# Vision block on eight cores: all large loads on one queue in a new order, the down product centred before it is scaled, and another order of work

## The diff under test

- ScalarE's queue keeps only the three small loads (the columns, the projection bias twice). Five loads move to SyncE's queue, which now issues all large loads without a wait: x in five pieces instead of four (6, 4, 8, 8 and 8 rows), the norm's row apart from the other two broadcast rows, and the order is that of first use.
- The convolution waits for the piece that holds its own rows.
- At the end of a block `center_down` first writes PSUM sum plus mean times row to a buffer (the convolution's, free by then), which frees the bank and needs no variance; `scale_out` then multiplies by the factor and adds the residual. The scale of the ternary weights goes into the variance, so `coefficients` is gone.
- In the last block the sum over g takes its eighth part by four matmuls of one column more, without the last addition on VectorE.
- The lists of calls of all five engines are ordered anew (some 350 lines of the diff, cut here but for the start of two).

```diff
-        XCH = (10, 18, 26, 34)
+        XCH = (6, 10, 18, 26, 34)
...
-        def last_load(pair):
-            return next(i for i, r in enumerate(XCH) if r >= 2 * GR * (pair + 1) + 2)
+        def last_load(b):
+            first, rows = block_rows(b)
+            return next(i for i, r in enumerate(XCH) if r >= first + rows + 2)
...
 SyncE
-                first = 0
-                for i, last in enumerate(XCH):
-                    sp.dma_start(xpad[:, first:last, :], x[:, first:last, :]).then_inc(S[f"x_in{i}"], 16)
-                    first = last
-                    if i == 0:
-                        sp.dma_start(proj[:], proj_in).then_inc(S["proj_in"], 16)
-                sp.wait_ge(S["wqk_in"], 32)
+                load_x(0)
+                sp.dma_start(proj[:], proj_in).then_inc(S["proj_in"], 16)
+                load_x(1)
+                load_rows(0, 1, "norm_in")
+                load_x(2)
+                sp.dma_start(wqk_n, wqk_in).then_inc(S["wqk_in"], 16)
+                sp.dma_start(w_last, last_in.to_broadcast([P, 3 * D])).then_inc(S["wqk_in"], 16)
+                load_x(3)
+                load_x(4)
+                load_rows(1, 3, "bc_in")
                 sp.dma_start(w1n, w1_in.rearrange("p h n -> p (h n)")).then_inc(S["w12_in"], 16)
                 sp.dma_start(w2n, w2_in.rearrange("p c d -> p (c d)")).then_inc(S["w12_in"], 16)
+                sp.dma_start(wv[:], wv_in).then_inc(S["wvo_in"], 16)
+                sp.dma_start(wo[:], wo_in).then_inc(S["wvo_in"], 16)
...
 TensorE, token_sums(m, i)
-                    if i == 0:
+                    if i == 0 and m < GB_ - 1:
                         pe.wait_ge(S["g_done"], NC * m + 8)
                         pe.wait_ge(S["s1_done"], 7 * m + 7)
                         parts = [s12[:, 0, :]]
+                    elif i == 0:
+                        pe.wait_ge(S["g_done"], NC * m + NC)
+                        pe.wait_ge(S["s1_done"], 7 * m + 6)
+                        parts = [s12[:, 0, :], g[:, (NC - 1) % GB, :]]
...
 TensorE, the list
-                convolve(1, 0)
                 conv_bias()
+                convolve(1, 0)
...
 ScalarE
                     act.dma_start(cols[:], cols_in).then_inc(S["cols_in"], 16)
                     for part in (0, 32):
                         act.dma_start(brow[part:part + 1, :], rows_in_).then_inc(S["rows_in"], 16)
-                    act.dma_start(bc[:], bc_in.to_broadcast([P, 3 * D]).rearrange("p (k d) -> p k d", k=3)).then_inc(S["bc_in"], 16)
-                    act.dma_start(wqk_n, wqk_in).then_inc(S["wqk_in"], 16)
-                    act.dma_start(w_last, last_in.to_broadcast([P, 3 * D])).then_inc(S["wqk_in"], 16)
-                    act.dma_start(wv[:], wv_in).then_inc(S["wvo_in"], 16)
-                    act.dma_start(wo[:], wo_in).then_inc(S["wvo_in"], 16)
...
                 load_constants()
+                bias_columns()
                 diagonal(0)
                 diagonal(1)
-                bias_columns()
...
 VectorE
-                def coefficients(m):
-                    dve.wait_ge(S["rstdF_done"], m + 1)
-                    need(dve, S["fin_done"], T * m)
-                    ts(smF[:, 4, :], smF[:, 3, :], a2c[:], None, ALU.mult)
-                    tt(smF[:, 5, :], smF[:, 3, :], smF[:, 0, :], ALU.mult).then_inc(S["coef_done"], 1)
-
-                def scale_out(m, t):
-                    dve.wait_ge(S["coef_done"], m + 1)
-                    dve.wait_ge(S["f2_done"], NC * m + NC)
-                    dve.wait_ge(S["res_done"], m + 1)
-                    stt(res[m % 2][:, t, :], psM[t // 2][:, (t % 2) * D:(t % 2 + 1) * D], smF[:, 4, t:t + 1], res[m % 2][:, t, :],
-                        ALU.mult, ALU.add).then_inc(S["u_done"], 1)
-
-                def center_out(m, t):
-                    dve.wait_ge(S["u_done"], T * m + t + 1)
-                    stt(res[m % 2][:, t, :], g2w_bc[:], smF[:, 5, t:t + 1], res[m % 2][:, t, :], ALU.mult, ALU.add).then_inc(S["fin_done"], 1)
+                def center_down(m, t):
+                    dve.wait_ge(S["ssum_done"], m + 1)
+                    dve.wait_ge(S["f2_done"], NC * m + NC)
+                    if m:
+                        dve.wait_ge(S["fin_done"], T * (m - 1) + t + 1)
+                    stt(centred[:, t, :], g2w_bc[:], smF[:, 0, t:t + 1], psM[t // 2][:, (t % 2) * D:(t % 2 + 1) * D],
+                        ALU.mult, ALU.add).then_inc(S["u_done"], 1)
+
+                def scale_out(m, t):
+                    dve.wait_ge(S["u_done"], T * m + t + 1)
+                    dve.wait_ge(S["rstdF_done"], m + 1)
+                    dve.wait_ge(S["res_done"], m + 1)
+                    stt(res[m % 2][:, t, :], centred[:, t, :], smF[:, 3, t:t + 1], res[m % 2][:, t, :],
+                        ALU.mult, ALU.add).then_inc(S["fin_done"], 1)
```

More of the change, by code:

```diff
@@ L249, in _, with load_x, load_rows @@
             def _(sp):
-                first = 0
-                for i, last in enumerate(XCH):
-                    sp.dma_start(xpad[:, first:last, :], x[:, first:last, :]).then_inc(S[f"x_in{i}"], 16)
-                    first = last
-                    if i == 0:
-                        sp.dma_start(proj[:], proj_in).then_inc(S["proj_in"], 16)
-                sp.wait_ge(S["wqk_in"], 32)
+                def load_x(i):
+                    first = XCH[i - 1] if i else 0
+                    sp.dma_start(xpad[:, first:XCH[i], :], x[:, first:XCH[i], :]).then_inc(S[f"x_in{i}"], 16)
+                def load_rows(first, last, name):
+                    rows = bc_in[:, first * D:last * D].to_broadcast([P, (last - first) * D])
+                    sp.dma_start(bc[:, first:last, :], rows.rearrange("p (k d) -> p k d", d=D)).then_inc(S[name], 16)
+                load_x(0)
[8 more added lines that the diff above has]
+                load_rows(1, 3, "bc_in")
                 sp.dma_start(w1n, w1_in.rearrange("p h n -> p (h n)")).then_inc(S["w12_in"], 16)
                 sp.dma_start(w2n, w2_in.rearrange("p c d -> p (c d)")).then_inc(S["w12_in"], 16)
+                sp.dma_start(wv[:], wv_in).then_inc(S["wvo_in"], 16)
+                sp.dma_start(wo[:], wo_in).then_inc(S["wvo_in"], 16)
                 for b in range(GB_):
@@ L645, in _ @@
                 up(0, 4)
+                down(0, 0)
+                output_product(1, 0)
                 up(0, 5)
-                output_product(1, 0)
+                up(0, 6)
                 transpose_q(2, 0)
+                output_product(1, 1)
                 transpose_q(2, 1)
-                up(0, 6)
-                output_product(1, 1)
-                down(0, 0)
+                up(0, 7)
                 down(0, 1)
-                up(0, 7)
                 attend(2, 0)
@@ L716, in _ @@
                 transpose_x2(3, 1)
+                down(2, 4)
                 token_sums(2, 0)
-                down(2, 4)
                 up(3, 0)
@@ L721, in _ @@
                 up(3, 1)
+                down(2, 5)
                 up(3, 2)
-                down(2, 5)
+                up(3, 3)
                 down(2, 6)
-                up(3, 3)
                 down(2, 7)
@@ L890, in _ @@
                 diagonal(7)
-                diagonal(8)
                 gelu_y(0, 0)
                 gelu_y(0, 1)
+                diagonal(8)
                 square_y(0, 0)
@@ L943, in _ @@
                 square_y(5, 1)
+                high_keys(0, 1)
                 take_xT(3, 1)
+                gelu_y(6, 0)
                 norm_z(4, 0)
-                gelu_y(6, 0)
                 norm_z(4, 1)
+                norm_z(4, 2)
+                gelu_y(6, 1)
+                norm_z(4, 3)
+                high_keys(1, 0)
                 square_y(6, 0)
-                norm_z(4, 2)
-                norm_z(4, 3)
-                gelu_y(6, 1)
+                square_y(6, 1)
                 exps(2)
-                high_keys(0, 1)
-                square_y(6, 1)
+                take_xT(4, 0)
+                high_keys(1, 1)
                 norm_z(5, 0)
@@ L1730, in _ @@
                 high_x(0)
+                split_weights()
+                stats_z(1, 0)
+                stats_z(1, 1)
                 epsilons(1)
-                stats_z(1, 0)
-                convolve(3, 0)
-                stats_z(1, 1)
-                convolve(3, 1)
                 gather_z(1)
                 variance_z(1)
+                convolve(3, 0)
+                convolve(3, 1)
+                stats_z(2, 0)
                 epsilons(2)
-                stats_z(2, 0)
                 convolve(3, 2)
-                split_weights()
                 stats_z(2, 1)
                 gather_z(2)
+                variance_z(2)
                 convolve(3, 3)
-                variance_z(2)
-                stats_z(3, 0)
-                convolve(3, 4)
-                high_x(1)
-                convolve(3, 5)
-                top(0, 0)
-                top(0, 1)
-                shift(0, 0)
+                top(0, 0)
```

(145 more changed lines are left out.)

372 lines of the change are left out of this document (182 added, 190 removed).

## The program it belongs to

```
h = rmsnorm(gelu(proj(depthwise_conv3x3(x) + conv_b) + proj_b)) * norm_w    # 64 -> 256 channels
n = layernorm(h)
q, k, v = n @ Wq + bq, n @ Wk + bk, n @ Wv + bv                             # 16 heads of 16
q, k = softmax(q), softmax(k)                                               # over the 16 of a head
y = (q @ (k^T v)) / (q . sum(k)) + q
h = h + y @ Wo + bo
# feed-forward, on layernorm(h)
g = gelu(layernorm1(.) @ ternary(w1).T + b1)                                # 256 -> 1024
out = h + layernorm2(g) @ ternary(w2).T + b2                                # 1024 -> 256
```

## Baseline

| what | value |
|---|---|
| time, median of 3 runs | 253.19 us (252.86 to 254.11) |
| the profiled execution: its own time | 250.53 us |
| its span, slowest core (others from 244.3) | 248.8 us |
| VectorE busy | 212.9 us (86%) |
| TensorE busy | 208.9 us (84%) |
| GpSimd, ScalarE busy | 179.9 us, 176.2 us |
| TensorE busy in 0 to 10, 10 to 30, 30 to 60 us | 0.00, 16.92, 24.12 us |
| TensorE busy in 60 to 100, 130 to 180 us | 34.80, 47.86 us |
| granted clock in 60 to 100, 130 to 180, 235 to 249 us | 0.83, 1.00, 0.75 |
| share of the chain that ended last | PE 48%, DVE 25%, ACT 10%, issue 7% |

### Its profile

The page is one execution under the profiler, slowest core; times in us unless marked ns, Lnnn a source line. Parts: engine busy times, 40 slices in busy tenths (PEclk is TensorE's granted clock), DMA queues, the critical chain, the costliest instruction groups (busy, mean ns, idle before and its releaser), DMA issues.

```text
span 248.8 us, 4396 instructions; the slowest of 8 cores (244.3 to 248.8 us)
## 1 busy us (share of the span) xinstructions
PE 208.9 (84%) x1482; PEld 154.9 (62%) x1482; DVE 212.9 (86%) x462; ACT 176.2 (71%) x317; POOL 179.9 (72%) x164
## 2 busy tenths in 40 slices
PE   0399598774959999998899999989999998798890
PEld 0264255453638988887678647866787666554680
DVE  1637999989999999777979899999998999738985
ACT  0643978999799989770832899979886884658600
POOL 5008598978988979995398979998678855756420
PEclk9999979899577999999999999999999999769977
DMA  6957000000000000000000000000200001100013
GB/s 150 189 206 319 0 1 4 0 3 0 0 0 5 0 3 0 0 3 0 3 0 4 0 0 3 0 1 0 71 16 4 0 1 42 46 0 0 0 59 114
DMA packets 4107, 7.75 MB, mean 31 GB/s; under 512 B 498, under 2 KB 2548, under 8 KB 3828
## 3 DMA queue, kind: packets, MB, share of 16 engines
q1 hardware_dynamic: 3216, 5.61, 7.0%
q10 hardware_dynamic: 868, 1.86, 3.0%
HBM read 5.36 MB, written 2.10 MB: 30 GB/s over the span
## 4 chain that ended last, share of the span: by engine, by line
PE 48%; DVE 25%; ACT 10%; issue 7%; POOL 5%; ACTq 3%; DVEq 0%; POOLq 0%
PE psM L361 9%; PE psK L347 8%; PE psP L490 5%; PE psM L500 4%; PE psK L463 4%; PE psM L292 4%; DVE conv L1437 3%; DVE e_keys L1634 3%; PE psP L308 3%; DVE late L1644 3%; PE psP L520 2%; PE psX L325 2%; DVE y L1669 2%; PE psM L347 2%; ACT late L852 2%
## 5 line engine op out<-in xcount | busy, mean ns | idle before, releaser
L1227 POOL TENSOR_TENSOR late<-late,e_keys 128x512 f32<-128x512 f32 x23 | 33.5, 1459 | 15.9 <-ACT e_keys L865 14.3
L852 ACT ACTIVATE late<-psP,b1c,gelu_scale 128x512 f32<-128x512 f32 x32 | 24.4, 777 | 10.4 <-PE psP L490 9.5
L500 PE MATMUL psM<-w2T,x_lo 128*128 128x256 f16 x128 | 30.7, 281 | 1.2 <-issue 1.1
L500 PE MATMUL psM<-w2T,e_keys 128*128 128x256 f16 x128 | 30.6, 282 | 0.0
L1634 DVE SCALAR_TENSOR_TENSOR e_keys<-late,g2c,x_lo 128x512 f16<-128x512 f32 x32 | 28.6, 902 | 0.3 <-ACT x_lo L859 0.3
L347 PE MATMUL psK<-wqk_hi,xT_hi 128*128 128x256 f16 x80 | 23.4, 293 | 3.6 <-ACT xT_lo L793 2.6
L292 PE MATMUL psM<-xpad,q_all 128*128 128x256 f32 (+1 forms) x36 | 15.9, 573 | 10.6 <-ACT q_all L757 10.1
L1644 DVE TENSOR_TENSOR late<-late 128x512 f32<-128x512 f32 x24 | 21.6, 899 | 3.4 <-ACT late L852 3.3
L859 ACT ACTIVATE x_lo<-late,g2c 128x512 f16<-128x512 f32 x29 | 20.7, 723 | 4.4 <-PE psM L500 3.8
L347 PE MATMUL psK<-wqk_lo,xT_hi 128*128 128x256 f16 x80 | 23.4, 292 | 0.0
L347 PE MATMUL psK<-wqk_hi,xT_lo 128*128 128x256 f16 x80 | 23.3, 291 | 0.0
(11 more groups left out here) (196 smaller groups left out, 644.6 us busy)
## 6 DMA issues: line engine op xcount, KB each, us to landing
late<-in_w SPq DMA_DIRECT2D x2, 1024.0 KB, 7.4
out<-y SPq DMA_DIRECT2D x6, 256.0 KB, 2.3
xpad<-in_x SPq DMA_DIRECT2D x3, 264.0 KB, 11.6
late<-in_wqk ACTq DMA_DIRECT2D x1, 512.0 KB, 11.4
out<-y SPq DMA_DIRECT2D x4, 128.0 KB, 1.8
bc<-in_bc ACTq DMA_DIRECT2D x1, 384.0 KB, 9.6
late<-in_last ACTq DMA_DIRECT2D x1, 384.0 KB, 13.0
xpad<-in_x SPq DMA_DIRECT2D x1, 330.0 KB, 4.2
```

Source lines behind the costliest of these rows:

```text
L500: ins = mm(psM[t // 2][:, (t % 2) * D:(t % 2 + 1) * D], ga[:, c % HB, t * P:(t + 1) * P], w2T[:, c, :], start=(c == 0 and t % 2 == 0 and g ...
L852: fn(g[:, c % GB, :], psP[c % 2][:], ACT.Gelu, scale=gelu_scale[:], bias=b1c[:, c:c + 1]).then_inc(S["g_done"], 1)
L1227: tt(s12[:, 1, :], s12[:, 1, :], sq[:, c % SB, :], ALU.add).then_inc(S["sum_done"], 1)
```

## On the chip

The kernel now needs 0.65% less time.

The changed kernel takes 251.65 us (median of 19 runs, 249.18 to 254.22) against 253.15 us before (19 runs). The ratio is 0.9935 with a 95% interval of 0.9909 to 0.9962: faster by 0.4 to 0.9%, where 1.5% had been forecast. In some executions of either kernel a die's cores run longer at a lower clock; medians in this document are over all runs, ratios and means over cores leave those executions out (4 of the 19 of the changed kernel). The profiled execution took 250.77 us; its slowest core is core 2.

A forecast was written before the change was run, and what follows sets the result against it. Only ScalarE's queue was taken to hold TensorE back at the start, with TensorE and VectorE 90% busy or more in most middle slices. 253.2 - 3.0 - 1.0 = 249.2 us, taken as 249.4, between 246.3 and 252.6.

The forecast's parts named there:

- the 3.0 us that the start was to pass on: Kernel start: TensorE's earlier first matmul moves VectorE's third block and the end 3.0 us earlier, after what VectorE takes back.
- About 4 us earlier: Kernel start: ScalarE, left with three small loads, makes the first diagonal by about 6 us; TensorE begins about 4 us earlier.
- the old chain of waits: First half: waits run from TensorE's first matmul to VectorE's convolution of the third block at 23.62 us, passing most gain on.
- load landing: Kernel start: with VectorE's earlier work, what takes back part of TensorE's about 4 us, leaving 3.0 us.
- the softest term: Middle: the down product's bank comes free without waiting for the variance and the new order fills gaps, 1.0 us estimated.
- At the very end nothing was expected: Kernel end: coefficients were ready at 242.18 us, before the last matmul ended at 243.14, so leaving them out gains nothing.
- The rival of a longer stretch at the lower clock in the middle: Middle: earlier load lengthens the lowered clock, losing about 5 us, ending near 254.5 us; chance of slower 0.07.
- x landing late: Start: one queue delivers later x pieces, behind the attention weights, too late for blocks 3 and 4; chance of slower 0.07.

## Looking back

### Why the prediction was wrong

The forecast was 249.4 us: 3.0 us from an earlier start of TensorE, which was to reach VectorE and the end, plus 1.0 us from the block's end and the order (together 249.2). The change measured 251.65 against 253.15 us, ratio 0.9935 (0.9909 to 0.9962). The direction was right, but a gain of 1.5 us stands where 3.8 had been forecast. The step that failed is the 3.0 us that the start was to pass on: the first half of the kernel ended 1.2 us later, not 3.0 sooner. The gain there is comes from the second half, which took 1.4 us less, and most of that goes with less time at TensorE's lower clock. So the direction came out right by a term that carried a quarter of the forecast, and by a clock that the forecast did not count on: that was luck.

Stages are given here as means over the eight cores of one profiled execution. The third block is the third part of the convolution, the first that VectorE and TensorE share; the key sums are the point where ScalarE copies the transposed sums of keys times tokens, which ends the first half.

**The start.** The forecast took ScalarE's load issues for the only thing that holds TensorE back. Freed of five of them, ScalarE was ready at about 2.0 us as forecast, but its table load then waited for GpSimd's constants until 4.76 us (8.24 before). TensorE starts at 6.68 us on the slowest core, where about 6 had been forecast. "About 4 us earlier" was moreover read from one core; as a mean over the eight TensorE's first matmul was at 9.19 us before and 6.75 after, 2.4 us. And it is another matmul: the new order puts the bias first, and the convolution's first matmul, with the first diagonal, came at 9.02 us against 9.19. With the new loads in the old order it came at 6.75. The Trainium skill ("DMA: Bandwidth & Descriptors", "Rules for kernel authors") says that spreading DMAs over several issuing engines brings no bandwidth and only saves the issuing sequencer's time. By that rule the move could free ScalarE and nothing more; the trace agrees as far as it goes, with the issue time on SyncE instead, where two pieces of x took 4.35 us to issue.

**From TensorE to VectorE.** The prediction let the gain run along the old chain of waits to VectorE's third block, and took 1 us off for what VectorE's earlier work and "load landing" would take back. It missed that the change itself put a wait into VectorE's list. Splitting the output bias needs two broadcast rows, which are now SyncE's tenth load; VectorE stood before it for 3.26 us on one core and up to 10.46 us on another, where before no wait stood in front of it, though the result is first used at about 130 us. The third block started not 3.0 us earlier but 0.5 us later (23.86 against 23.39). With that one call moved to a later place in the list it started at 22.28 us; with GpSimd's wait for the attention weights (until 16.87 us) gone too, at 21.90. With all loads put back as before, the order and the block's end as changed, the kernel took 251.14 us (ratio 0.9902, 0.9864 to 0.9939), not told apart from the changed kernel: beside the new order the earlier start brought nothing that the time shows. With the new loads alone, in the old order, the key sums came 0.2 us sooner (114.33 against 114.53) and the ratio was 0.9881 (0.9796 to 0.9966, two runs), which does not settle what they are worth there.

**Why only VectorE's start counts there.** From VectorE's third block to the key sums the changed kernel takes 91.55 us on the fastest core and within 0.05 us of that on five of eight, whether VectorE got there at 21.6 or 26.0 us; VectorE was busy for 52 to 53 of the 54 us from 26 to 80. On these cores a later start of VectorE came out at the key sums in full; TensorE had started at 6.7 to 6.8 us on all of them, so its start did not decide it. The call that waited for the rows takes 1.05 us, and moved into that stretch it went with about 1.2 us more, so moving it brought 1.6 us at the third block and 0.4 us at the key sums.

**The order of the first half cost 1.2 us.** This term was not in the prediction. With the old order the same way takes 90.4 us on the fastest core instead of 91.55. With the first half of each list put back in the old order the key sums came at 114.37 us instead of 115.69, and the mean over cores of the timed runs fell by 1.3 us; the slowest core, which sets the time, gained only 0.4 us, and the ratio, 0.9919 (0.9890 to 0.9948), is not told apart from the changed kernel's.

**The second half, "1.0 us, the softest term": the main cause of the gain.** From the key sums to the end the changed kernel took 130.70 us against 132.13, 1.4 us less, while the first half ended 1.2 us later. The five profiled kernels with the new order of the second half took 130.7 to 131.3 us. The two others with the old one, the kernel before with the new loads alone and with the new end of the block alone, took 133.4 us each. The closest pair, the new loads with all else as before (133.39) and the changed kernel with the first half of each list in the old order (130.83), differs only in the order of the second half and the new end. The new end alone, in the old order, did not shorten this stretch (132.5 us on five cores against 131.8 on seven of the kernel before, those with a low stretch of clock before 200 us left out), so in the profiles it is the order. Early freeing of the bank, which the prediction gave as the reason, does not show by itself. In the timed runs the kernel with the new end alone was nevertheless faster than before (0.9946, 0.9904 to 0.9987), and its interval overlaps the whole change's; how much of the time is the order's and how much the new end's stays open. At the very end nothing was expected and 0.3 us was lost: last matmul to end 5.69 us before, 6.02 after, 6.08 with the new end alone. What VectorE waits for there was not separated.

**The clock.** The rival of a longer stretch at the lower clock in the middle did not come true: from 60 to 100 us the granted clock was 0.83 to 0.91 on the eight cores before and 0.93 to 1.00 after. That of x landing late did not either: no engine of the changed kernel waited for x, the late load was another. The granted clock counts in the second half, where it was not looked for. The table gives, as means over the eight cores, the time that TensorE spent at 1.2 GHz instead of 2.4 between the key sums and its last matmul (twice the length of the stretch times what the granted clock lacks to 1):

| kernel | at the lower clock | key sums to end |
|---|---|---|
| before | 8.1 us | 132.13 us |
| before, new loads alone | 11.1 | 133.39 |
| before, new end of the block alone | 9.4 | 133.36 |
| changed | 5.1 | 130.70 |
| changed, VectorE's wait removed | 5.4 | 131.26 |
| changed, GpSimd's wait removed too | 4.6 | 130.97 |
| changed, loads as before | 5.9 | 131.14 |
| changed, first half in the old order | 4.6 | 130.83 |

For single cores this is the answer from the key sums to the last matmul, core 5 of the kernel before and then core 7 of the changed one (columns: stretch, its length, busy us and instructions of PE, PEld, DVE, ACT, POOL, granted clock, DMA share, GB/s):

```profile
114.99:241.06 126.07, 116.80 (x804) 85.89 (x802) 114.75 (x233) 88.95 (x138) 90.15 (x66) 0.97 0.04 14
```

```profile
118.01:242.07 124.06, 115.55 (x812) 86.69 (x810) 114.60 (x225) 89.42 (x138) 92.22 (x66) 0.99 0.04 13
```

Over the 64 profiled cores a microsecond at the lower clock goes with 0.44 us more up to the last matmul, by a straight line with a step between the two orders (an estimate from these traces). The last matmul came 1.8 us closer to the key sums (124.68 us against 126.45); by that line the 3.0 us less at the lower clock are worth some 1.3 us of it, and what is left is about what the later end took back. Of the 24 cores with the old second half none was at the lower clock for less than 6.7 us in this stretch, of the 40 with the new one 23 were, for 3.1 to 3.4 us. In the old order some cores moreover drop to 0.94 on average between 145 and 200 us, that is 1.2 GHz for some 6.8 us of it. In the kernel before this is core 4; its answer for 145 to 200 us comes first, that of core 3 after it (same columns):

```profile
145.00:200.00 55.00, 52.83 (x346) 38.92 (x346) 49.82 (x101) 45.02 (x74) 44.54 (x32) 0.94 0.03 11
```

```profile
145.00:200.00 55.00, 52.85 (x362) 39.51 (x361) 52.79 (x106) 47.98 (x80) 45.16 (x33) 1.00 0.03 11
```

Core 4 took 2.9 us longer than core 3 from the key sums to the last block's first gelu (103.36 against 100.43 us). Of the 24 cores with the old second half, in three kernels, 6 had it; of the 40 with the new one, in five kernels, none. The time is that of the slowest core, so such a stretch on one core of eight is enough. Why the clock stays up longer in the new order is open: TensorE had been busy for 19.1 of the 20 us from 130 to 150 on core 4, and as long on core 3, which did not drop; in the changed kernel it was busy for 19.6 on every core. The clock was not changed by itself, so its part in the 1.4 us rests on the fit above. The timed runs have no stages on record; over the whole span their mean granted clock was 0.94 before and 0.965 after, in line with the profiles.

### What to carry to other kernels

Before crediting an earlier start, look up in every engine's list the calls that wait for what the change loads later: an engine that runs one fixed list stops at a wait long before anyone needs the result. Credit a gain only at the engine that is full afterwards, and read the start over all cores, not on the slowest one alone. Fill idle stretches with calls that have no wait, and do not move them into a full stretch. Before a shorter stage is put down to its new order, compare the granted clock in it, core by core.

### What the runs showed that was not expected

- The same load lands at very different times on the eight cores: the wait for the two broadcast rows ended at 13.78 us on core 3 and at 21.99 us on core 0 of the changed kernel.
- TensorE's start before the change spread from 7.5 to 11.0 us over the cores, after it from 6.67 to 6.83.
- A stretch at the lower clock cost nothing where VectorE was full and much where TensorE was. From the third block to the key sums core 2 of the changed kernel had a granted clock of 0.93 and took 91.59 us, core 4 had 0.98 and took 91.55. With the order of the second half the same, the key sums to the end took 130.1 to 130.3 us on cores that stayed at the full clock from 200 to 225 us, and 134.0 us on two cores with 0.66 from 215 to 225 us (the changed kernel with VectorE's wait alone removed).
